# A state-space first layer taken by halves of the sequence

### What does this kernel compute?

```python
xc = conv_general_dilated(transpose(x), conv_w, padding=[(1, 1)], feature_group_count=256) + conv_b  # 4 taps
xc = pad(xc, one position)            # 1023 -> 1024 positions
proj = transpose(xc) @ Win + b_in     # delta (16), B_in (32, mean of pairs), C (32, mean of pairs)
A = -exp(A_log)
dA = softplus(delta) * A
A_bar = exp(dA)
B_bar = where(abs(A) < eps, taylor(dA), (A_bar - 1) / A_safe) * B_in
h[t] = A_bar[t] * h[t-1] + B_bar[t]   # scan along the sequence
y = C * h @ Wout + b_out
x = layernorm(x + y)
logits = x @ gate_w.T + gate_b        # then softmax, top 2 of 8 experts, their products
```

### What was edited?

The unit of the first layer is no longer one batch but half the sequence of one batch: units 0 to 3 are the first halves of the four batches, units 4 to 7 the second halves. The two first positions of the second halves, which the taps of the first halves reach over to, come by a transfer of their own and are turned apart. Softplus, decay and scan of the first half stand between the taps of units 4, 5 and 6, 7. The first three norm steps stand between the parts of the second half's softplus and scan. Every batch has a place of its own for its taps; the place of the last and the softplus buffers move to another region, and the load of the second weights waits for projections and logits instead of the scans. The output buffer is released when ScalarE has read its two batches, and routing waits for the root alone.

```diff
-XC = 3
+HL = L // 2
+EDGE = TAPS - 2
...
-        xc = carve(W2, at, XC, KT, L)
-        assert at[0] <= E * HT * D
-        at = [B * KT * (L + 4)]
-        s_u, s_v, s_q, s_y = [carve(W2, at, L) for _ in range(4)]
+        xc = [carve(W2, at, KT, L) for _ in range(B - 1)]
+        xc.append(carve(W1, [O_AT], KT, L))
+        at = [0]
+        s_u, s_v, s_q, s_y = [carve(W1, at, L) for _ in range(4)]
+        assert at[0] <= W1_CUR
+        at = [B * KT * (L + 4) + (B - 1) * KT * L]
...
+        edge = rowD[0:B, 0:EDGE * D]
...
-            sp.dma_start(X[:, 0:4, :], x_tiles[:, 0:4, :]).then_inc(s("x_in0"), 16)
-            for g in range(1, NT // 4):
-                sp.dma_start(X[:, 4 * g:4 * g + 4, :], x_tiles[:, 4 * g:4 * g + 4, :]).then_inc(s(f"x_in{g}"), 16)
+            for h in range(2):
+                for b in range(B):
+                    g = 2 * b + h
+                    sp.dma_start(X[:, 4 * g:4 * g + 4, :], x_tiles[:, 4 * g:4 * g + 4, :]).then_inc(s(f"x_in{g}"), 16)
...
-            sp.wait_ge(s("scanC_ready"), 2)
-            sp.wait_ge(s("logits_x"), B)
+            sp.wait_ge(s("proj_done"), 2 * B)
+            sp.wait_ge(s("logits_x"), 2 * B)
...
+            act.dma_start(edge, x[:, HL:HL + EDGE, :].rearrange("b r d -> b (r d)")).then_inc(s("consts_in"), 16)
...
+            def first_taps(u):
+                h, b = u // B, u % B
+                if u == 0:
+                    act.wait_ge(s("consts_in"), 16 * 5)
+                    act.wait_ge(s("padded"), 2 + B)
+                act.wait_ge(s("xT_ready"), 2 * u + 2)
+                if u == B:
+                    act.wait_ge(s("gwT_ready"), 1)
                 for k in range(KT):
+                    nc.scalar.activation(xc[b][:, k, HL * h:HL * h + HL - h], xT[:, b, k, HL * h:HL * h + HL - h], ACT.Identity,
+                                         bias=cb[:, k:k + 1], scale=cw[:, k, 0:1]).then_inc(s("first_tap"), 1)
...
+            def rows_in(u):
+                h, b = u // B, u % B
+                act.wait_ge(s("proj_done"), u + 1)
+                for kind, row in enumerate((rowD, rowB, rowC)):
+                    own = slice(2 * NS * kind, 2 * NS * (kind + 1))
+                    nc.scalar.activation(row[32 * b:32 * b + 2 * NS, HL * h:HL * (h + 1)], bank(2 + u % 4)[own, :],
+                                         ACT.Identity, bias=b_rows[own, kind:kind + 1]).then_inc(s("rows_in"), 1)
+
+            halves = [slice(HL * h, HL * (h + 1)) for h in range(2)]
+
+            def soft_log(h):
+                own = halves[h]
                 act.wait_ge(s("soft_arg"), h + 1)
                 nc.scalar.activation(s_v[:, own], s_u[:, own], ACT.Exp).then_inc(s("act_step"), 1)
                 act.wait_ge(s("act_step"), h + 1)
                 nc.scalar.activation(s_u[:, own], s_v[:, own], ACT.Ln, bias=1.0).then_inc(s("soft_log"), 1)
+
+            def a_bar(h):
                 act.wait_ge(s("soft_plus"), h + 1)
+                nc.scalar.activation(scanA[:, halves[h]], s_v[:, halves[h]], ACT.Exp, scale=a_neg).then_inc(s("Abar_ready"), 1)
+
+            for u in range(5):
+                x_cols_in(u)
+                first_taps(u)
+            act.wait_ge(s("cols_in"), 16 * 4 * B)
+            nc.scalar.activation(a_exp, alog, ACT.Exp).then_inc(s("a_exp"), 1)
+            x_cols_in(5)
+            first_taps(5)
+            act.wait_ge(s("rows_bias"), 1)
+            rows_in(0)
+            rows_in(1)
+            x_cols_in(6)
+            first_taps(6)
+            rows_in(2)
+            x_cols_in(7)
+            first_taps(7)
+            rows_in(3)
+            soft_log(0)
+            act.wait_ge(s("gate_parts"), 1)
+            nc.scalar.copy(b1T[:, :], bank(0)[:, 0:E * HT])
+            nc.scalar.copy(woT.rearrange("p k n -> p (k n)"), bank(0)[:, E * HT:E * HT + 4 * NS]).then_inc(s("woT_ready"), 1)
+            rows_in(4)
+            a_bar(0)
             act.wait_ge(s("woG_done"), 1)
             for b in range(B):
                 own = slice(32 * b, 32 * b + 2 * NS)
                 last = nc.scalar.copy(woG[own, own], bank(0)[own, P:P + 2 * NS])
             last.then_inc(s("woG_ready"), 1)
+            rows_in(5)
+            rows_in(6)
+            rows_in(7)
+            soft_log(1)
+            a_bar(1)
...
-            for h in range(2):
-                logits_out(h)
+            logits_out(0)
             for j in range(TB):
+                if j == 3:
+                    logits_out(1)
                 act.wait_ge(s("ln1_root"), j + 1)
                 for b in range(B):
                     i = b * TB + j
                     last = nc.scalar.activation(X[:, i, :], psum[j % 3][:, 0, D * b:D * (b + 1)] if b < 2 else X[:, i, :], ACT.Identity,
                                                 bias=minus[:, i:i + 1], scale=rstd[:, i:i + 1])
+                    if b == 1:
+                        last.then_inc(s("x1_psum"), 1)
...
+            def edges_turned():
+                pe.wait_ge(s("consts_in"), 16 * 5)
+                for k in range(KT):
+                    for r in range(EDGE):
+                        at_ = B * (EDGE * k + r)
+                        last = nc.tensor.transpose(bank(5)[:, at_:at_ + B], edge[:, D * r + P * k:D * r + P * (k + 1)], ident[0:B, 0:B])
+                last.then_inc(s("gwT_done"), 1)
...
+            def project(u):
+                h, b = u // B, u % B
+                pe.wait_ge(s("convolved"), u + 1)
+                if u == 0:
                     pe.wait_ge(s("w96_ready"), 1)
+                if u >= 4:
+                    pe.wait_ge(s("rows_in"), 3 * (u - 3))
+                for k in range(KT):
+                    last = nc.tensor.matmul(bank(2 + u % 4)[0:WIDE, :], w96[:, k, :], xc[b][:, k, HL * h:HL * (h + 1)],
+                                            start=(k == 0), stop=(k == KT - 1))
                 last.then_inc(s("proj_done"), 1)
...
+            edges_turned()
+            for u in range(1, 5):
+                x_turned(u)
             project(0)
+            x_turned(5)
             project(1)
             logits_in(0)
+            x_turned(6)
             project(2)
-            parts_turned()
             logits_in(1)
+            x_turned(7)
             project(3)
-            parts_product()
-            pe.wait_ge(s("soft_plus"), 1)
             logits_in(2)
             logits_in(3)
+            parts_turned()
+            project(4)
+            logits_in(4)
+            logits_in(5)
+            project(5)
+            parts_product()
+            logits_in(6)
+            logits_in(7)
             def out_rows(j):
                 if j >= 3:
                     pe.wait_ge(s("y1_read"), j - 2)
-                    pe.wait_ge(s("x1_ready"), j - 2)
+                    pe.wait_ge(s("x1_psum"), j - 2)
                 for h in range(2):
                     last = nc.tensor.matmul(psum[j % 3][:, h, :], scanC[:, P * j:P * (j + 1)], woB[:, 512 * h:512 * h + 512],
                                             start=True, stop=(h == 1))
 ...
             pe.wait_ge(s("woG_ready"), 1)
-            pe.wait_ge(s("rows_in"), 3 * (XC - 1) + 2 * (B - XC) + 1)
-            pe.wait_ge(s("rowC_in"), B - XC + 2)
             pe.wait_ge(s("scanC_ready"), 1)
             out_rows(0)
+            logits_scan(0)
+            project(6)
+            pe.wait_ge(s("rows_in"), 3 * 6)
+            out_rows(1)
+            project(7)
+            pe.wait_ge(s("rows_in"), 3 * 8)
+            out_rows(2)
+            out_rows(3)
             pe.wait_ge(s("scanC_ready"), 2)
-            out_rows(1)
-            for h in range(2):
-                logits_scan(h)
-            for j in range(2, TB):
+            out_rows(4)
+            logits_scan(1)
+            for j in range(5, TB):
...
+            def convolve(u):
+                h, b = u // B, u % B
+                n = HL - h
+                own = slice(HL * h, HL * h + n)
+                dve.wait_ge(s("first_tap"), KT * (u + 1))
+                dve.wait_ge(s("gwT_ready"), 1)
                 for tap in range(1, TAPS):
                     for k in range(KT):
+                        last = V.scalar_tensor_tensor(out=xc[b][:, k, own], in0=xT[:, b, k, HL * h + tap:HL * h + tap + n],
+                                                      scalar=cw[:, k, tap:tap + 1], in1=xc[b][:, k, own],
...
+            def soft_arg(h):
+                dve.wait_ge(s("rows_in"), 3 * (B * h + B - 1) + 1)
+                own = halves[h]
                 V.scalar_tensor_tensor(out=s_u[:, own], in0=rowD[:, own], scalar=-1.0, in1=rowD[:, own], op0=ALU.mult, op1=ALU.min
                                        ).then_inc(s("soft_arg"), 1)
+
+            def soft_plus(h):
+                own = halves[h]
                 dve.wait_ge(s("soft_log"), h + 1)
                 V.scalar_tensor_tensor(out=s_v[:, own], in0=rowD[:, own], scalar=0.0, in1=s_u[:, own], op0=ALU.max, op1=ALU.add
                                        ).then_inc(s("soft_plus"), 1)
```

(180 more changed lines are left out.)

28 lines of the change are left out of this document (5 added, 23 removed).

### What does the profiler show before the change?

How to read it: one execution, slowest core, us unless ns; L and a number is a source line. 1 busy time by engine, 2 the same in 40 slices (tenths; PEclk the granted TensorE clock), 3 DMA queues, 4 the chain that set the end, 5 groups by cost and what they waited for, 6 DMA issues and landing times.

```text
span 1047.4 us, 21333 instructions
## 1 busy us (share of the span) xinstructions
PE 942.1 (90%) x5854; PEld 779.9 (74%) x5855; DVE 627.5 (60%) x1797; ACT 416.0 (40%) x1119; POOL 468.4 (45%) x620
## 2 busy tenths in 40 slices
PE   4975779999979999999999999639689999999996
PEld 3322669999979999999999999539556666666664
DVE  6688735554525455455114445341578899999985
ACT  5545623444424344443444434363223333333322
POOL 1013033434424343443344343230258888888873
PEclk7888689999989999999999999869899999999999
DMA  5029946586769999676877765550000000000000
GB/s 182 2 77 355 295 154 200 166 228 185 195 184 273 293 303 288 206 198 199 237 247 223 202 198 151 126 132 3 1 1 11 18 17 15 15 15 15 15 15 25
DMA packets 126018, 148.33 MB, mean 142 GB/s; under 512 B 52556, under 2 KB 104600, under 8 KB 125336
## 3 DMA queue, kind: packets, MB, share of 16 engines
q1 hardware_dynamic: 111288, 128.67, 38.7%
q0 software_dynamic: 13680, 19.05, 9.4%
q10 hardware_dynamic: 1008, 0.13, 0.1%
HBM read 120.18 MB, written 31.84 MB: 145 GB/s over the span
## 4 chain that ended last, share of the span: by engine, by line
PE 83%; DVE 9%; DMA 2%; SPq 2%; issue 2%; ACT 1%; POOL 1%; ACTq 0%; DVEq 0%; POOLq 0%
PE bank L1036 24%; PE bank L1046 22%; PE bank L1201 14%; PE bank L1239 8%; PE bank L1213 2%; PE bank L1015 2%; PE bank L1145 1%; PE bank L944 1%; PE bank L1134 1%; PE bank L1065 1%; DVE W L1318 1%; DVE stats L1382 1%; SPq L385 1%; PE bank L1124 1%; PE bank L1153 1%
## 5 line engine op out<-in xcount | busy, mean ns | idle before, releaser
L1036 PEld LDWEIGHTS bank<-X,W 128*128 128x128 f32 x2272 | 268.6, 194 | 12.3 <-issue 8.0
L1036 PE MATMUL bank<-X,W 128*128 128x128 f32 x2272 | 269.6, 278 | 7.6 <-DMA W<-in_L_ffn_w 6.4
L1046 PE MATMUL bank<-W,X 128*128 x1136 | 257.0, 379 | 0.7 <-DVE X L1515 0.7
L509 POOL DMA_INDIRECT x_rows<-X,scatter_ids x71 | 115.1, 1622 | 259.2 <-ACT X L763 110.5
L1046 PEld LDWEIGHTS bank<-W,X 128*128 128x128 f32 x1136 | 210.3, 190 | 26.8 <-issue 1.1
L750 ACT ACTIVATE X<-bank,b1T 128x128 f32<-128x128 f32 x568 | 161.7, 368 | 102.5 <-PE bank L1036 101.9
L1515 DVE TENSOR_TENSOR X<-bank,X 128x256 f32<-128x256 f32 x71 | 30.1, 424 | 268.5 <-PE bank L1046 268.5
L1201 PE MATMUL bank<-W 128*128 128x352 f32 x512 | 160.9, 468 | 0.9 <-ACT W L811 0.9
L1504 DVE SCALAR_TENSOR_TENSOR W<-kac,W 128x64 f32<-128x64 f32 x511 | 145.8, 285 | 16.5
L1201 PEld LDWEIGHTS bank<-W 128*128 128x128 f32 x512 | 96.9, 194 | 50.8 <-issue 3.2
L763 ACT ACTIVATE X<-X 128x256 f32<-128x256 f32 x71 | 36.1, 509 | 204.2 <-DVE X L1515 204.2
(11 more groups left out here) (247 smaller groups left out, 1067.3 us busy)
## 6 DMA issues: line engine op xcount, KB each, us to landing
W<-in_L_ffn_w SPq DMA_DIRECT2D x79, 1024.0 KB, 12.0
x_rows<-X SPq DMA_DIRECT2D x16, 512.0 KB, 7.4
X<-in_L_attn_x SPq DMA_DIRECT2D x8, 512.0 KB, 8.8
t_rows<-k_rows SPq DMA_DIRECT2D x4, 1024.0 KB, 9.3
R<-t_rows SPq DMA_DIRECT2D x4, 1024.0 KB
X<-x_rows SPq DMA_DIRECT2D x8, 512.0 KB, 7.5
out<-X SPq DMA_DIRECT2D x32, 128.0 KB, 1.7
v_rows<-W SPq DMA_DIRECT2D x3, 1024.0 KB, 11.9
```

The source lines that it names most:

```text
L509: pool.indirect_dma_start(out=x2_rows, in_=y_out[k], in_offset=None, compute_op=ALU.add, out_offset=bass.IndirectOffsetOnAxis(ap=scatter_i ...
L1036: last = nc.tensor.matmul(bank(2 + 2 * k + hb)[:, P * q:P * q + P], w1_cur[k][:, kt, (4 * hb + q) * P:(4 * hb + q + 1) * P], xgT[k][:, kt, ...
L1046: last = nc.tensor.matmul(bank(6)[:, 0:D], hT[k][:, q, :], W2[:, bass.ds(e * (HT * D) + q * D, D)], start=(q == 0), stop=(q == HT - 1))
```

### What were the times without the change?

| what | value |
|---|---|
| time, median of 3 runs | 1051.28 us |
| profiled execution's own time | 1049.16 us |
| its span | 1047.4 us |
| mean granted TensorE clock | 0.949 |
| TensorE matmul, busy | 942.1 us (90%) |
| VectorE, busy | 627.5 us (60%) |
| ScalarE, busy | 416.0 us (40%) |
| GpSimd, busy | 468.4 us (45%) |
| share of TensorE in the chain that ended last | 83% |

### What was predicted before the run?

First-layer chain, mostly VectorE, sets routing's start; TensorE-bound work behind moves along. Work of 68 us plus 6 us waits, then 13 us norm steps and 2 us root: routing gains 8 us, so 1043.0 us, range 1036 to 1049.

### Faster or slower?

Faster: a run takes 0.91% less time than it did.

The changed kernel takes 1043.9 us (median of 5 runs, 1040.0 to 1044.84) against 1052.72 us (5 runs, 1050.48 to 1055.02) for the kernel before: a ratio of 0.9909, 95% interval 0.9891 to 0.9927. Its profiled execution is the lowest of the five, 1040.0 us with a span of 1038.2 us; the one before took 1049.16 us with 1047.4 us.

What follows compares the result with a forecast made beforehand.

Steps and rivals of the forecast that it cites:

- The 8 us up to the routing: First layer, up to the routing: routing begins near 89 to 90 us instead of 97.6, a gain of 8 us.
- the end of the second scan: VectorE, first layer: 68 us of work and 6 us of waits end the second scan near 74 us, 3 us later.
- softplus and both scans: VectorE, before the second scan's end: softplus and both scans take about 13 us.
- The taps: VectorE, first layer: taps start near 12.5 us; 48 half-length taps at 0.69 us take 33 us instead of 29.6.
- The three norm steps: VectorE, before the second scan is over: three of eight norm steps at 2.6 us each, 8 us.
- the small set-up: VectorE, before the second scan's end: small set-up work of 1.5 us.
- the waits: VectorE, before the second scan's end: 6 us added for ScalarE's row copies and two more function table loads.
- The stretch behind the second scan: VectorE, second scan's end to routing: five norm steps, 13 us, and 2 us of root.
- the five norm steps: VectorE, behind the second scan: five norm steps at the pace of the chain before, 13 us.
- The picture that only five norm steps are left behind the second scan: VectorE: three of eight norm steps run before the second scan is over, so only five, 13 us, remain behind it.
- The two more function tables: ScalarE, before the first scan can go on: two more function tables loaded at 1.28 us each.
- The slower outcome that was feared: TensorE's clock halves, last four output blocks take twice their time: routing near 100 us, kernel 1054 us; slower given 0.06.

### Why was the prediction right, and where its sum was off?

The main cause: VectorE's work between the first tap and the routing is the same before and after, 68.5 us, and the change takes its idle time in that stretch from 16.84 to 9.84 us. Of the 7.0 us, about 4 come off the waits up to the second scan's end, 2.6 off the waits for the output products and 0.6 off the wait for the last root. With the taps starting 1.1 us later, routing begins 5.9 us earlier (91.69 instead of 97.60 us), and 2.0 us more come from one wait inside the routing, for the rank products (TensorE's counts of each token's place at its expert). Everything behind is moved: the time went from 1052.72 to 1043.9 us, a ratio of 0.9909 (0.9891 to 0.9927).

What of the change carries it was tried. With the three early norm steps put back behind the second scan and nothing else undone, the kernel took 1050.89 us (ratio 0.9984) and VectorE's idle time was 18.83 us; with the scan between the taps put back behind all taps as well, 1050.38 us (0.9979). The norm steps are what fills the second softplus's waits for ScalarE: some 5.1 us of the 9.0 us of idle time that came back are theirs. The other 3.9 us came with them, 1.8 from TensorE at a lower clock and 2.1 from an output block held up, so a kernel with its TensorE order fitted to late norm steps might lose less; that was not run. The idle time can be removed without halves too: in the kernel before, with the fourth batch's columns copied ahead of the wait for the row biases, the first projection started at 25.4 instead of 30.4 us and the kernel took 1046.49 us (0.9942); with the change's two waits at the routing as well, 1045.24 us (0.9930, 0.9906 to 0.9955). That interval overlaps the changed kernel's, so whether the halves give more than three moved waits is open.

Point by point:

- Direction and size were forecast rightly: 1043.0 us, of which 8 us were to be gained up to the routing, against 1043.9 us measured.
- The 8 us up to the routing were too many; 5.9 were measured. The step that was mis-sized is the end of the second scan, forecast near 74 us and measured at 76.4. The largest miss in its sum is softplus and both scans, put at 13 us: they took 14.1, and in the kernel before they take 14.0 between 54.52 and 71.15 us once the two row copies among them are left out. The taps started at 13.35 us and not 12.5, and took 33.6 us instead of 33. The three norm steps (8 and 7.9), the small set-up (1.5 and 1.6) and the waits (6 and 5.6) were right. Routing was forecast at 89 to 90 us and began at 91.69.
- The stretch behind the second scan was right, 15 us forecast and 15.3 measured. The forecast priced the five norm steps there without any wait for their output products and gave no reason; before, these waits were 3.8 us, and in the changed kernel, where four of the eight output blocks are multiplied ahead of the second scan's end, they are 1.2.
- What made the sum come right lies outside it: the prediction gave nothing for the wait for the rank products inside the routing, which brought 2.0 us. In the kernel before with the change's two waits at the routing alone, the stretch from the routing's start to the first gather fell by the same 2.0 us, from 35.82 to 33.86; the other of these waits, for the last root, gave 0.6 us ahead of the routing's start. So the total was right by two errors of opposite sign, and that the forecast came so close is luck.
- The picture that only five norm steps are left behind the second scan is true as arithmetic, but it doesn't say where the time comes from: a step moved ahead of the scan gains only as far as it fills a wait there. In the kernel before with the fourth batch's columns copied early, all eight steps stand behind the second scan, which ended at 65.5 us, and routing began at 92.0 us all the same.
- The two more function tables were priced at 1.28 us each, and they cost that: ScalarE's timeline of the changed kernel shows the second softplus (start, duration, line, operation), and one of VectorE's norm steps ran beside it from 63.99 to 66.6 us.

```profile
64.78 0.63 ACT L674 ACTIVATE W<-W 128x512 f32<-128x512 f32 x1
65.43 1.28 ACT L676 ACT_TABLE_LOAD   x1
66.73 0.63 ACT L676 ACTIVATE W<-W 128x512 f32<-128x512 f32 x1
67.37 1.28 ACT L680 ACT_TABLE_LOAD   x1
68.67 0.72 ACT L680 ACTIVATE R<-W,R 128x512 f32<-128x512 f32 x1
```

  The Trainium skill (ScalarE: Activation LUTs, What ACT_TABLE_LOAD costs) gives about 1283 ns for a load and about 1380 ns more for a drain. The load agrees with this trace (1283 ns); of the drain nothing shows, since the next function began 0.02 us behind each load, and here the measurement decides.
- The slower outcome that was feared, TensorE at half its clock in the last four output blocks, did not come about: the four products of each block took 1.88 to 1.98 us together, and the granted clock was 1.00 from 80 to 90 us. It did strike one block that stands ahead of the second scan's end (3.54 us from 71.07 us on, at a granted clock of 0.53), where it delayed nothing on VectorE.
- Not explained: the gain grows from 7.9 us at the first gather to 9.2 us at the spans' ends. Nothing that the change touches lies there, and the medians differ by 8.8 us.

### What carries over to other kernels?

Where one engine's work in a stage is fixed, add up its busy time and its idle time from the stage's first to its last instruction; a change of order can give back no more than the idle time, and each wait in that list is a place to look at. Ask first whether a wait can be shortened by moving one wait of another engine's program: in an in-order queue, work that is ready (the first projection here) can stand behind something that is not. An overlap pays when independent work stands exactly in the waits that are left; the same split with that work behind the waits took 1050.89 us, next to nothing below the 1052.65 us of the kernel before.

### What did the runs show of the hardware?

The same pause left TensorE in two different states. In the changed kernel and in the one with its norm steps put back, TensorE stood idle for 3.81 us before the first output block, behind the same instructions. The block's four products then took 1.95 us in the first, at a granted clock of 1.00 (2.4 GHz), and 3.75 us in the second, at 0.50 (1.2 GHz). What hung on it came later: in the second kernel ScalarE began to copy the last projected rows 51.2 us behind the first tap, in the first 49.3 us, so 1.8 us were lost to the clock. Why the clock fell in one and not in the other stays open.

The start of the stage varied as well: the arrival of the gate's weights, which starts VectorE's program, moved the first tap from 12.24 to 13.44 us in two kernels that are alike up to there (the kernel before, and the same with the two waits at the routing moved).
